# Layer 1 of a two-layer attention kernel: low parts on GpSimd, g's rows weighted by pairs of tiles, g's input by a transfer

### What does this kernel compute?

```python
# layer 1, xf: (b, 128, 4096), theta, phi and g: (b, 64, 4096)
theta = jnp.einsum('oc,bcn->bon', theta_w, xf) + theta_b[:, None]
phi = jnp.einsum('oc,bcn->bon', phi_w, xf) + phi_b[:, None]
g = jnp.einsum('oc,bcn->bon', g_w, xf) + g_b[:, None]
scores = jnp.einsum('bci,bcj->bij', theta, phi)
attention = jax.nn.softmax(scores, axis=-1)
out = jnp.einsum('bci,bij->bcj', g, attention)
out = jnp.einsum('oc,bcn->bon', W_w, out) + W_b[:, None]
return x + out.reshape(b, c, h, w)
```

### Which lines change?

The low parts of all split tiles are computed by GpSimd instead of VectorE, with the same subtraction. GpSimd weights the rows of g of two tiles in one instruction (two whole ones, or two split ones) instead of one tile at a time. The 512 columns of x from which g is projected are brought to `x_stage` by a DMA transfer instead of a GpSimd copy. In the computation of the weights the difference of the maxima goes into the bias and scale of ScalarE's exponential, the product with the sums goes to GpSimd, and the last product is a `tensor_scalar` for each tile. The order lists of all engines are new, and GpSimd has one too. Which tiles are whole and which are split stays as it was, and so do TensorE's instructions for them. Some helpers for counting are new, and buffers are placed anew; the diff is cut to the part that computes.

```diff
-WHOLE = (0, 1)
-SPLIT = (2, 3)
+KIND = ('WWPP', 'WWPP', 'WWPP', 'WWPP')
 HALVES = (slice(0, 2), slice(2, 4))
-NW, NS = len(WHOLE), len(SPLIT)
 HL_RING = 4
-
-
-
-PE_ORDER = ("SPSPPSSP", "PTSPSPPSS", "PSPSPSPS", "PGSPSSPSP")
-
-
-ACT_ORDER = ("H2 H3 E0 E1 H6 E2 E3".split(), "H3 T0 E0 E1 H6 E2 E3".split(), "H3 E0 E1 H6 E2 E3".split(),
-             "H3 E0 E1 D0 E2 E3 D1".split())
-
-
-DVE_ORDER = ("M0 L2 M1 L3 M2 M3".split(), "L2 T0 M0 L3 M1 A0 M2 M3".split(), "L2 M0 L3 M1 A1 M2 M3".split(),
-             "L2 G0 M0 L3 M1 D0 M2 A2 R0 M3 W0 D1 A3 R1 W1".split())
+FLAT = "".join(KIND)
+IS_SPLIT = [k != "W" for k in FLAT]
+N_SPLIT = sum(IS_SPLIT)
+N_WHOLE = NQ * NT - N_SPLIT
+N_BY = {k: FLAT.count(k) for k in "PD"}
+assert N_SPLIT % HL_RING == 0
+
+def split_at(n):
+
+    turn, at = divmod(n, NQ * NT)
+    return turn * N_SPLIT + sum(IS_SPLIT[:at])
+
+def whole_at(n):
+
+    turn, at = divmod(n, NQ * NT)
+    return turn * N_WHOLE + at - sum(IS_SPLIT[:at])
+
+def low_at(n):
+
+    turn, at = divmod(n, NQ * NT)
+    return turn * N_BY[FLAT[at]] + FLAT[:at].count(FLAT[at])
+
+def is_split(n):
+
+    return IS_SPLIT[n % (NQ * NT)]
+
+def kind_at(n):
+
+    return FLAT[n % (NQ * NT)]
+
+FIRST_SPLIT = [k.count("W") for k in KIND]
+MOST_SPLIT = NT - min(FIRST_SPLIT)
+assert all(k[:w] == "W" * w and "W" not in k[w:] for k, w in zip(KIND, FIRST_SPLIT))
+
+PE_ORDER = ('SSPPSPSP', 'TPSSPPSSP', 'PSSPPSSP', 'PGSSPSSPP')
+
+ACT_ORDER = ('E0 H6 E1 E2 H7 E3'.split(),
+             'T0 H6 E0 E1 E2 E3 H7'.split(),
+             'E0 E1 H6 E2 E3'.split(),
+             'H3 E0 E1 D0 E2 E3 D1 H6 H7'.split())
+
+DVE_ORDER = ('M0 M1 M2 M3'.split(),
+             'A0 T0 M0 M1 M2 M3'.split(),
+             'M0 M1 A1 M2 M3'.split(),
+             'A2 G0 M0 M1 D0 M2 M3 R0 D1 W0 A3 R1 W1'.split())
+
+POOL_ORDER = ('G0 L2 L3'.split(),
+             'G0 L2 L3 L6'.split(),
+             'G0 L3'.split(),
+             'G0 L2 L3 T0 R0 R1'.split())
...
+            def x_chunks(b):
+
+                sp.wait_ge(s_x1, b * NG + NG)
+                sp.dma_start(xs[:, :], xr[:, 0:N]).then_inc(s_xs, 16)
+                with sp.Fori(0, NG - 1) as g:
+                    sp.wait_ge(s_w1[1], Groups(sp, b, g, NG)(1, 1))
+                    sp.dma_start(xs[:, :], xr[:, bass.ds(g * N + N, N)]).then_inc(s_xs, 16)
...
-                    if t in WHOLE:
-                        i = WHOLE.index(t)
-                        pe.wait_ge(s_gw, gi(NQ * NW, q * NW + i + 1))
+                    if not is_split(n):
+                        pe.wait_ge(s_gw, gi(NQ, q + 1))
                         for c in range(2):
-                            ins = mm(a[:, c * N:(c + 1) * N], gwh[q % 2][:, i, :],
+                            ins = mm(a[:, c * N:(c + 1) * N], gwh[q % 2][:, t, :],
                                      f[:, q, t, c * N:(c + 1) * N], start=(t == 0), stop=False)
                         ins.then_inc(s_pvf, 1)
                     else:
-                        i = SPLIT.index(t)
-                        m = q * NS + i
-                        pe.wait_ge(s_g, gi(NQ * NS, m + 1))
-                        pe.wait_ge(s_lo1, gi(NQ * NS, m + 1))
+                        m = split_at(n)
+                        pe.wait_ge(s_g, gi(NQ, q + 1))
+                        pe.wait_ge(s_lo1[kind_at(n)], gi(N_BY[kind_at(n)], low_at(n) + 1))
                         for part in (hlh, hll):
                             for c in range(2):
-                                ins = mm(a[:, c * N:(c + 1) * N], ghl[q % 2][:, i, :],
+                                ins = mm(a[:, c * N:(c + 1) * N], ghl[q % 2][:, t, :],
                                          part[m % HL_RING][:, c * N:(c + 1) * N],
                                          start=False, stop=(t == NT - 1 and part is hll))
                         ins.then_inc(s_pvs[m % HL_RING], 1)
...
-                    m = q * NS + SPLIT.index(t)
-                    act.wait_ge(s_pvs[m % HL_RING], gi(NQ * NS // HL_RING, CREDIT + m // HL_RING))
+                    m = split_at(n)
+                    act.wait_ge(s_pvs[m % HL_RING], gi(N_SPLIT // HL_RING, CREDIT + m // HL_RING))
                     act.activation(hlh[m % HL_RING], f[:, q % NQ, t, :], ACT.Copy).then_inc(s_hi1, 1)
 
...
-                    if has_pv and t in WHOLE:
-                        act.wait_ge(s_pvf, gi(NQ * NW, q * NW + WHOLE.index(t) + 1))
+                    if has_pv and not is_split(n):
+                        act.wait_ge(s_pvf, gi(N_WHOLE, whole_at(n) + 1))
                     elif has_pv:
-                        act.wait_ge(s_lo1, gi(NQ * NS, q * NS + SPLIT.index(t) + 1))
+                        act.wait_ge(s_lo1[kind_at(n)], gi(N_BY[kind_at(n)], low_at(n) + 1))
                     exp_1(score_home(uses, b, n, first_run), n)
 
                 def efac(h):
-                    act.wait_ge(s_df1[h], gi(1, 2))
-                    act.activation(efac1[:, :, HALVES[h]], diff1[:, :, HALVES[h]], ACT.Exp).then_inc(s_e1[h], 1)
+                    act.wait_ge(s_mn1[h], gi(1, 2))
+                    for t in range(HALVES[h].start, HALVES[h].stop):
+                        ins = act.activation(efac1[:, :, t], nm1[:, :, t], ACT.Exp, bias=nmin1[:, t:t + 1], scale=-1.0)
+                    ins.then_inc(s_e1[h], 1)
...
-                    dve.wait_ge(s_mn1[h], nxt(1, 1))
-                    dve.tensor_tensor(diff1[:, :, c], nmin1[:, c].unsqueeze(1).broadcast_to([P, NQ, 2]), nm1[:, :, c],
-                                      ALU.subtract).then_inc(s_df1[h], 1)
 
                 def row_sums(h):
                     c = HALVES[h]
-                    for t in range(c.start, c.stop):
-                        home = score_home(uses, b, (NQ - 1) * NT + t, first_run)
-                        dve.wait_ge(home.s_free, home.given_up)
-                    dve.wait_ge(s_e1[h], nxt(1, 1))
-                    dve.tensor_tensor(ez1[:, :, c], efac1[:, :, c], z1[:, :, c], ALU.mult).then_inc(s_ez1[h], 1)
                     dve.wait_ge(s_ez1[h], nxt(1, 1))
                     dve.tensor_reduce(zsum1[:, c], ez1[:, :, c].rearrange("p q t -> p t q"), AXX, ALU.add).then_inc(
                         s_zs1[h], 1)
...
                     dve.wait_ge(s_zs1[h], nxt(1, 1))
                     dve.reciprocal(zrec1[:, c], zsum1[:, c]).then_inc(s_zr1[h], 1)
                     dve.wait_ge(s_zr1[h], nxt(1, 1))
-                    dve.tensor_tensor(wgt1[:, :, c], efac1[:, :, c], zrec1[:, c].unsqueeze(1).broadcast_to([P, NQ, 2]),
-                                      ALU.mult).then_inc(s_w1[h], 1)
+                    for t in range(c.start, c.stop):
+                        ins = dve.tensor_scalar(wgt1[:, :, t], efac1[:, :, t], zrec1[:, t:t + 1], None, ALU.mult)
+                    ins.then_inc(s_w1[h], 1)
...
-                part = gtmp[:, :].rearrange("p (t c) -> p t c", t=NS)
+                part = gtmp[:, :].rearrange("p (t c) -> p t c", t=MOST_SPLIT)
+
+                def g_whole(q):
+
+                    c = slice(0, FIRST_SPLIT[q])
+                    if q == 0:
+                        pool.wait_ge(s_w1[0], gi(1, 1))
+                    pool.tensor_tensor(gwh[q % 2][:, c, 0:CI], rows[:, c, :],
+                                       wgt1[:, q, c].unsqueeze(2).broadcast_to([P, c.stop, CI]),
+                                       ALU.mult).then_inc(s_gw, 1)
+
+                def g_split(q):
+
+                    c = slice(FIRST_SPLIT[q], NT)
+                    if q == 0:
+                        for half in range(2):
+                            pool.wait_ge(s_w1[half], gi(1, 1))
+                    hi_half, lo_half = ghl[q % 2][:, c, 0:CI], ghl[q % 2][:, c, CI:P]
+                    pool.wait_ge(s_g, gi(NQ, q))
+                    pool.tensor_tensor(part[:, 0:NT - c.start, :], rows[:, c, :],
+                                       wgt1[:, q, c].unsqueeze(2).broadcast_to([P, NT - c.start, CI]),
+                                       ALU.mult).then_inc(s_gt, 1)
+                    pool.wait_ge(s_gt, gi(NQ, q + 1))
+                    pool_copy(hi_half, part[:, 0:NT - c.start, :],
+                              zeros[:, 0:CI].unsqueeze(1).broadcast_to([P, NT - c.start, CI])).then_inc(s_gh, 1)
+                    pool.wait_ge(s_gh, gi(NQ, q + 1))
+                    pool.tensor_tensor(lo_half, part[:, 0:NT - c.start, :], hi_half.bitcast(F32), ALU.subtract).then_inc(s_g, 1)
+
+                def lo(n):
+
+                    q, t = n // NT, n % NT
+                    m = split_at(n)
+                    pool.wait_ge(s_hi1, gi(N_SPLIT, m + 1))
+                    pool.tensor_tensor(hll[m % HL_RING], f[:, q % NQ, t, :], hlh[m % HL_RING].bitcast(F32),
+                                       ALU.subtract).then_inc(s_lo1["P"], 1)
+
+                def row_products(h):
+
+                    c = HALVES[h]
+                    for t in range(c.start, c.stop):
+                        home = score_home(uses, b, (NQ - 1) * NT + t, first_run)
```

(113 more changed lines are left out.)

### What does the profiler show before the change?

How to read it: one execution, slowest core, us unless ns; L and a number is a source line. 1 busy time by engine, 2 the same in 40 slices (tenths; PEclk the granted TensorE clock), 3 DMA queues, 4 the chain that set the end, 5 groups by cost and what they waited for, 6 DMA issues and landing times.

```text
span 3288.9 us, 41509 instructions
## 1 busy us (share of the span) xinstructions
PE 2965.5 (90%) x11280; PEld 2049.7 (62%) x11280; DVE 2729.7 (83%) x2975; ACT 2149.0 (65%) x3209; POOL 1933.5 (59%) x1845
## 2 busy tenths in 40 slices
PE   5999988999799998999979999899997999989998
PEld 3777765555567766555556777555555777756654
DVE  6888868888788886888868888688887888868888
ACT  3677766666367776666547777666655677766664
POOL 1788884334278888333427888733333888873333
PEclk9999999999999999999999999999999999999999
DMA  3667750000367774000047777400004677730001
GB/s 99 158 160 165 166 128 0 0 0 23 106 155 168 163 167 114 1 0 0 32 110 161 165 164 162 103 1 0 0 35 127 160 165 161 165 83 0 0 0 51
DMA packets 303542, 297.33 MB, mean 90 GB/s; under 512 B 35554, under 2 KB 298338, under 8 KB 302946
## 3 DMA queue, kind: packets, MB, share of 16 engines
q1 hardware_dynamic: 302208, 296.10, 37.9%
q10 hardware_dynamic: 1250, 0.23, 0.0%
HBM read 19.37 MB, written 8.39 MB: 8 GB/s over the span
## 4 chain that ended last, share of the span: by engine, by line
PE 35%; DVE 21%; issue 20%; POOL 12%; SPq 5%; ACT 4%; DMA 1%; DVEq 0%; ACTq 0%; POOLq 0%
POOL operands_r L1311 9%; PE bank_pair L653 8%; PE score_slot L507 8%; PE score_slot L593 7%; DVE st L993 6%; SPq L461 5%; DVE st L1030 3%; PE bank_pair L663 3%; DVE work L987 3%; DVE operands_r L1097 3%; PE bank_pair L535 2%; PE bank_pair L537 2%; PE bank_pair L536 2%; DVE acc L1090 2%; ACT work L776 2%
## 5 line engine op out<-in xcount | busy, mean ns | idle before, releaser
L507 PE MATMUL score_slot<-operands_r 128*128 128x512 f32 x3072 | 796.9, 400 | 75.7 <-ACT work L765 62.8
L776 ACT ACTIVATE work<-score_slot,st 128x1024 f32<-128x1024 f32 x488 | 544.8, 1116 | 414.5 <-DVE st L993 407.1
L1311 POOL TENSOR_TENSOR operands_r<-acc,operands_r 128x1024 fp32r<-128x1024 f32 x256 | 608.0, 2392 | 285.3 <-ACT operands_r L788 283.8
L1030 DVE TENSOR_REDUCE st<-score_slot 128x1 f32<-128x1024 f32 x496 | 594.8, 1210 | 192.1 <-PE score_slot L507 188.7
L507 PEld LDWEIGHTS score_slot<-operands_r 128*128 128x128 f32 x3072 | 569.8, 190 | 248.8 <-ACT work L765 95.1
L765 ACT ACTIVATE work<-score_slot,st 128x1024 f32<-128x1024 f32 x512 | 568.0, 1110 | 178.8 <-DVE st L1030 164.0
L993 DVE TENSOR_REDUCE st<-score_slot 128x1 f32<-128x1024 f32 x488 | 595.4, 1221 | 85.7 <-PE score_slot L593 73.9
L593 PE MATMUL score_slot<-operands_r 128*128 128x512 f32 x1952 | 619.2, 439 | 45.7 <-ACT work L776 35.9
L1311 POOL TENSOR_TENSOR operands_r<-work,operands_r 128x1024 fp32r<-128x1024 f32 x256 | 609.5, 2397 | 73.6 <-ACT operands_r L788 73.3
L987 DVE STREAM_TRANSPOSE work<-work 128x1024 f32<-128x1024 f32 x512 | 620.0, 1228 | 20.8 <-ACT work L765 11.4
L653 PE MATMUL bank_pair<-work,g_whole 128*128 128x512 f32 x1024 | 481.8, 595 | 34.3 <-POOL g_whole L1363 34.3
(11 more groups left out here) (151 smaller groups left out, 3151.7 us busy)
## 6 DMA issues: line engine op xcount, KB each, us to landing
acc<-work SPq DMA_DIRECT2D x1024, 128.0 KB, 2.3
work<-work SPq DMA_DIRECT2D x1024, 128.0 KB, 2.3
work<-in_x SPq DMA_DIRECT2D x20, 512.0 KB, 5.8
x_residual<-in_x SPq DMA_DIRECT2D x4, 2048.0 KB, 7.8
out<-x_residual SPq DMA_DIRECT2D x16, 512.0 KB, 2.7
wk_sb<-wk_t ACTq DMA_DIRECT2D x1, 64.0 KB
setup_only<-wo_t ACTq DMA_DIRECT2D x1, 64.0 KB
setup_only<-wq_t SPq DMA_DIRECT2D x1, 64.0 KB
```

Of the source, the lines that this page charges most:

```text
L507: ins = mm(s[:, c * N:(c + 1) * N], a[:, t * P:(t + 1) * P], kk[:, q * QW + c * N:q * QW + (c + 1) * N], start=first, stop=last)
L776: act.activation(f[:, q, t, :], home.bank[:, :], ACT.Exp, bias=nm1[:, q, t:t + 1], accum_out=z1[:, q, t:t + 1]).then_inc(home.s_free, 1)
L1030: dve.tensor_reduce(dst, slot[u % 2][:, :], AXX, ALU.max, negate=True).then_inc(s_max, 1)
L1311: pool.tensor_tensor(in_blocks(ptl[i]), swapped_pair(n), in_blocks(pth[i].bitcast(F32)), ALU.subtract).then_inc(s_lod, 1)
```

### What were the times without the change?

| | before |
|---|---|
| median of 3 runs | 3285.32 us (3282.41 to 3293.66) |
| the profiled execution's own time | 3290.6 us |
| its span | 3288.9 us |
| busy: TensorE (PE) | 2965.5 us, 90% |
| busy: VectorE (DVE) | 2729.7 us, 83% |
| busy: ScalarE (ACT) | 2149.0 us, 65% |
| busy: GpSimd (POOL) | 1933.5 us, 59% |
| granted TensorE clock, mean | 0.991 |
| inside one layer 1 (500 to 700 us): PE, DVE, ACT, POOL busy | 186.08, 174.61, 134.64, 70.88 us of 200 |

### What did the forecast say?

It took layer 1 to be nearest bound by TensorE, with about 4 us of waits a group. Steady groups' 67 us plus perhaps 3 gave 3285 - 70 = 3215 us; it predicted 3218 us, 8 times in 10 between 3180 and 3268.

### Faster or slower?

Faster: a run takes 2.8% less time than it did.

The changed kernel takes 3192.6 us (median of 4 runs, 3191.11 to 3202.03), the kernel before took 3288.5 us on the same chip (median of 4 runs, 3282.41 to 3293.66, three of which gave the 3285.3 us in the table of before). The ratio is 0.9718, with a 95% interval of 0.9699 to 0.9737; the two medians alone give 0.9708. The profiled execution took 3191.1 us, its span is 3189.4 us.

The account below looks back on a forecast made before the run.

Parts of the forecast that it names:

- What bounds layer 1, and what can be won: Layer 1: TensorE, nearest to full, has 37.6 us of work per 41.6 us group; the change wins about 4 us at most.
- Layer 1's size: Layer 1: a group takes about 39.2 us, 2.4 us less; 28 steady groups give 67 us, image ends perhaps 3 more.
- The low parts on VectorE as the cause: Layer 1: low parts stand between VectorE's maxima; removing 8 of about 1.3 us cuts VectorE from 87% to near 62% busy.
- GpSimd has room: Layer 1: 8 subtractions of 2.40 us add 19.2 us a group to GpSimd; some 30 us of 39, which fits.
- The end of the group: Layer 1: weights follow the last exponential, first split tiles wait for g's rows and a low part; 1.5 us of waits remain.
- The step that failed: Layer 1: without VectorE's two-SBUF-input low parts, GpSimd's 2.40 us subtractions are not slowed; layer 0 was not considered.
- The way to a slower kernel: Layer 1: late low parts hold back exponentials, stalling ScalarE and slots; 1 us more a group gives about 3315 us; slower 0.09.

### Why was the prediction right in its direction, and what it missed?

The change made the kernel 95.9 us faster, 3288.5 to 3192.6 us. Two causes are shown. In layer 1 the low parts (the subtractions for the split tiles) left VectorE's queue, and new order lists cover the weights that come late at a group's end: 67 us by the traces. In layer 0 the chain of the softmax weights no longer waits for GpSimd: 33 us by the traces, 34 and 39 us by two runs. The prediction named 3218 us; its sum was 3285 - 70 = 3215 us.

- **What bounds layer 1, and what can be won.** It put TensorE's own work at 37.6 us in a group of 41.6 us. This held: the group now takes 39.18 us, TensorE is busy 195.4 of 200 us inside layer 1 where it was 186.1, and its pieces take what they took, 1.72 us for a whole tile and 0.92 us for a score tile. The split tiles, which it took at 0.92 us without a measured line for them, take 0.91 to 0.93 us, but for one of 1.17 us in each group.
- **Layer 1's size.** It allowed 39.2 us for a group and 70 us for all; measured were 39.18 us and 67.3 us.
- **The low parts on VectorE as the cause.** With the low parts alone back on VectorE the kernel took 3274.7 us, 82 us more, and each group 42.0 us, with low part, maximum, low part, exponential and scores in one chain. So this cause was right; VectorE, which was to fall to 62% busy, fell to 68%, 135.3 of 200 us. The prediction gave the order lists no price, and they have one. With the whole change but the old order lists the kernel took 3328.1 us, more than before the change, because TensorE waited 3.05 us at a group's end and then mostly ran at the lower clock (a granted 0.51), 4 matmuls in up to 3.65 instead of 1.72 us. With the new lists only around a group's end it took 3212.8 us. The new lists with the low parts back on VectorE gain nothing in layer 1 either, so the low parts and the lists gain it together. The lists are needed in good part for another piece of the change, which the prediction did not count: GpSimd now also multiplies the factors with the sums, and its second product delays the first rows of g by 1.8 us with the old lists. Whether the low parts on GpSimd would gain with the old lists and this chain left on VectorE was not run, and neither were the pairs of g's rows and the transfer of x by themselves. The prediction came out right here since the change had all of it.
- **GpSimd has room.** It expected some 30 us of 39 and an undisturbed 2.40 us for each low part. It is busy 138.6 of 200 us, 27 us a group, and a low part takes 2.38 us.
- **The end of the group.** It left 1.5 us of waits, put mainly on the split tiles behind g's rows and a low part, and worked out from no measured line. The total fits (39.18 - 37.6 = 1.6 us), in part by luck, as the place was only partly right: TensorE idles 0.35 us before the first whole tile, a score tile at 617.59 us starts 0.36 us late for its slot, which ScalarE gives back, and one split tile behind a low part takes 1.17 us instead of 0.92 us.
- **The step that failed: the sum had no term for layer 0.** It took from its own reading that VectorE instructions with two SBUF inputs and GpSimd's hold each other up, but asked only what this costs GpSimd in layer 1. The change also puts two small results of layer 0, the minimum and the 16 factors, in PSUM. Before, the short products of layer 0 stood beside GpSimd's subtractions of 2.40 us and took about 1,000 ns; with one operand in PSUM they take 164 and 169 ns. Putting only these two back in SBUF brought 3226.6 us, 34 us more; putting only them in PSUM in the kernel before brought 3252.2 us from 3291.3 us. These 33 us are missing from the sum: with the 67 us of layer 1 they make the 99.5 us that the span lost, where 70 us were forecast. That 3218 us came within 26 us of the measured 3192.6 us owes nothing to this step.
- **The way to a slower kernel** that it named, exponentials held back by late low parts on GpSimd, did not come: in 560 to 800 us ScalarE's exponentials wait for VectorE's maxima (55.5 us) and for products (6.6 us), and for GpSimd not at all.

That an instruction of either engine lasts until the other's is over is stated by the Trainium skill too: "SBUF — State Buffer", in "SBUF: two separate sides", has VectorE instructions with two SBUF inputs and GpSimd's share one pair of ports, which whoever starts first holds for the whole instruction. The trace agrees: a product of 16 columns from 157.69 us ended at 158.49 us, GpSimd's subtraction near 158.42 us, and with one operand in PSUM the same product took 0.16 us while GpSimd ran.

### What carries over to other kernels?

When long GpSimd instructions run, look at the short VectorE instructions with two SBUF inputs in a dependent chain. If their mean is many times that of a reduction of the same size, try one operand in PSUM: here two small buffers paid 34 to 39 us of about 3290 us. When work moves to a slower engine, read from the last input to the first consumer of the chain that it lengthens, and see that TensorE has as much other work between the two; a move and its order lists belong to one change: here the changed kernel with the old lists was 135 us slower than with the new ones. And read every hunk of a diff for the stages that it touches, also those that only place buffers.

### What was not expected of the hardware?

A pause of TensorE of 3.05 us was mostly enough for the lower clock. In the changed kernel with the old order lists such a pause of 3.05 or 3.06 us stands at 24 group ends. At 22 of them the next 4 matmuls of a whole tile took 2.46 to 3.65 us; where they took 3.65 us, the granted clock was 0.51, TensorE's level of 1.2 GHz. At the other two they took 1.95 and 1.96 us. What decides between the two is not shown. After the pause of 0.35 us in the changed kernel the granted clock stayed at 1.00, and 8 such matmuls took 3.67 us. The slow matmuls cost up to 1.9 us for a pause that was only 2.7 us longer.
